# Attention: value products of two neighbouring heads in one set of 512-column passes

### Which function is being tuned?

```python
def _L0_attn_b_ref(x, w_qkv, w_pre, w_post, w_out, b_out):
    ...
    q = apply_rope(q)
    k = apply_rope(k)
    scale = D ** (-0.5)
    dots = jnp.einsum('bhid,bhjd->bhij', q, k) * scale
    dots = jnp.einsum('bhij,gh->bgij', dots, w_pre)
    attn = jax.nn.softmax(dots, axis=-1)
    attn = jnp.einsum('bhij,gh->bgij', attn, w_post)
    out = jnp.einsum('bhij,bhjd->bhid', attn, v)
    out = out.transpose(0, 2, 1, 3).reshape(B, T, E)
    return out @ w_out.T + b_out
```

### Which lines change?

The high and the low parts of the transposed softmax now lie in one tensor each, so that two neighbouring heads can be given to TensorE as one moving operand of 2 x 256 columns. TensorE takes no value products at even turns; at odd turns it takes those of heads m - 1 and m together, into one whole bank. VectorE adds nothing at even turns and both heads at odd ones. The number of columns that pass is the same; the value matmuls are half as many.

```diff
-        HH = [sb(f"HH{n}", [P, CHUNK], F32R) for n in range(5)]
-        HL = [sb(f"HL{n}", [P, CHUNK], F32R) for n in range(5)]
+        HHS, HLS = sb("HHS", [P, 5 * CHUNK], F32R), sb("HLS", [P, 5 * CHUNK], F32R)
+        HH = [HHS[:, n * CHUNK:(n + 1) * CHUNK] for n in range(5)]
+        HL = [HLS[:, n * CHUNK:(n + 1) * CHUNK] for n in range(5)]
...
+        PAIRH, PAIRL = ([S[:, n * 2 * CHUNK:(n + 1) * 2 * CHUNK].rearrange("p (h j i) -> p h j i", h=2, j=TB)
+                         for n in range(RING // 2)] for S in (HHS, HLS))
...
+            def add_head(x, k):
+                acc = OT[:, bass.ts(x // HEADS, T)]
+                dve.wait_ge(SH["pv"], x + 1)
+                dve.wait_ge(SH["acc"], x + 1)
+                nc.vector.scalar_tensor_tensor(acc, bank[4 + k // 2][:, k % 2 * T:(k % 2 + 1) * T],
+                                               WPOST[:, bass.ds(x % HEADS, 1)], acc,
+                                               ALU.mult, ALU.add).then_inc(SH["acc"], 1)
...
-                if live(m):
-                    acc = OT[:, bass.ts(m // HEADS, T)]
-                    dve.wait_ge(SH["pv"], m + 1)
-                    dve.wait_ge(SH["acc"], m + 1)
-                    nc.vector.scalar_tensor_tensor(acc, bank[4 + r % 2][:, 0:T], WPOST[:, bass.ds(m % HEADS, 1)], acc,
-                                                   ALU.mult, ALU.add).then_inc(SH["acc"], 1)
+                if live(m) and r % 2 == 1:
+                    add_head(m - 1, r - 1)
+                    add_head(m, r)
...
-                if live(m):
+                if live(m) and r % 2 == 1:
                     pe.wait_ge(SH["lo"], m + 1)
-                    if r == 0:
+                    if r == 1:
                         pe.wait_ge(SH["vl"], m // HEADS + 1)
                     for j in range(TB):
-                        js, vs = slice(j * T, (j + 1) * T), slice(j * P, (j + 1) * P)
-                        last = split3(j == 0, bank[4 + r % 2][:, 0:T], VH[half][:, vs], VL[half][:, vs],
-                                      PTH[r][:, js], PTL[r][:, js], stop=j == TB - 1)
-                    last.then_inc(SH["pv"], 1)
+                        vs = slice(j * P, (j + 1) * P)
+                        last = split3(j == 0, bank[4 + r // 2].rearrange("p (h i) -> p h i", h=2), VH[half][:, vs],
+                                      VL[half][:, vs], PAIRH[r // 2][:, :, j, :], PAIRL[r // 2][:, :, j, :],
+                                      stop=j == TB - 1)
+                    last.then_inc(SH["pv"], 2)
```

### What does the profiler show before the change?

One profiled execution on the slowest core, in us unless ns is written; L12 is line 12 of the kernel. 1 busy time (PEld: TensorE's weight loads), 2 busy tenths in 40 slices (PEclk: granted clock), 3 DMA queues, 4 the chain that ended last, 5 costly groups with the idle time before them and its releaser, 6 DMA issues.

```text
span 625.6 us, 11811 instructions
## 1 busy us (share of the span) xinstructions
PE 575.5 (92%) x3194; PEld 489.3 (78%) x3194; DVE 500.0 (80%) x1223; ACT 463.3 (74%) x1164; POOL 348.3 (56%) x454
## 2 busy tenths in 40 slices
PE   4778389999999879999999999999999789999996
PEld 3554376877877759999999999999999558787874
DVE  5687978767778878999999999999888687685764
ACT  3988355866655369999999999999999366667653
POOL 3000238777576486555665566555654067775764
PEclk9989769999999999999999999999999899999998
DMA  9000000000000000000000000000000000000001
GB/s 284 10 0 0 1 35 0 2 1 1 1 1 1 0 2 0 0 2 0 0 0 0 0 0 0 0 0 1 0 2 1 1 1 1 0 18 2 17 1 34
DMA packets 8367, 6.49 MB, mean 10 GB/s; under 512 B 1296, under 2 KB 7696, under 8 KB 8336
## 3 DMA queue, kind: packets, MB, share of 16 engines
q1 hardware_dynamic: 7776, 5.67, 3.0%
q10 hardware_dynamic: 560, 0.46, 0.2%
HBM read 5.07 MB, written 1.05 MB: 10 GB/s over the span
## 4 chain that ended last, share of the span: by engine, by line
PE 80%; DVE 8%; ACT 5%; issue 3%; POOL 2%; DMA 1%; POOLq 0%; ACTq 0%; DVEq 0%
PE PS L1529 17%; PE PS L191 16%; PE PS L192 16%; PE PS L193 16%; PE PS L1549 9%; PE PS L1243 1%; PE PS L1380 1%; DVE FW L470 1%; POOL HL L376 1%; DVE stats L458 1%; DMA ID<-ident 1%; DVE F L570 1%; POOL rs L327 1%; PE PS L1437 1%; PE PS L1488 1%
## 5 line engine op out<-in xcount | busy, mean ns | idle before, releaser
L376 POOL TENSOR_TENSOR HL<-F,HH 128x512 fp32r<-128x512 f32 (+1 forms) x104 | 134.6, 1296 | 59.2 <-ACT HH L1132 58.1
L434 POOL TENSOR_TENSOR F<-F,rz 128x256 f32<-128x256 f32 x128 | 78.9, 617 | 101.7 <-DVE rz L869 101.1
L1529 PE MATMUL PS<-F,FW 128*128 (+1 forms) x512 | 131.3, 380 | 0.3 <-issue 0.3
L1203 ACT ACTIVATE F<-PS,nmax 128x256 f32<-128x256 f32 x256 | 120.6, 484 | 3.0 <-DVE nmax L878 3.0
L873 DVE TENSOR_TENSOR HL<-PS,HH 128x512 fp32r<-128x512 f32 x128 | 88.5, 691 | 23.5 <-ACT HH L1198 21.0
L1125 ACT ACTIVATE F<-PS 128x512 f32<-128x512 f32 (+1 forms) x104 | 62.2, 598 | 54.9 <-PE PS L193 53.6
L743 DVE TENSOR_TENSOR F<-F,PS 128x512 f32<-128x512 f32 x88 | 60.2, 685 | 44.9 <-ACT F L1125 35.6
L191 PE MATMUL PS<-HH,VH 128*128 128x256 f32 x256 | 95.8, 374 | 0.2 <-DVE HL L873 0.2
L1529 PEld LDWEIGHTS PS<-F,FW 128*128 128x128 f32 x512 | 87.6, 190 | 7.3 <-issue 0.5
L878 DVE TENSOR_REDUCE nmax<-PS 128x2 f32<-128x512 f32 x128 | 87.1, 681 | 0.2
L1132 ACT CAST HH<-F 128x512 fp32r<-128x512 f32 (+1 forms) x104 | 64.3, 618 | 27.6 <-DVE F L749 27.0
(11 more groups left out here) (192 smaller groups left out, 1191.9 us busy)
## 6 DMA issues: line engine op xcount, KB each, us to landing
X<-x SPq DMA_DIRECT2D x4, 256.0 KB, 5.5
out<-X SPq DMA_DIRECT2D x4, 256.0 KB, 2.3
FW<-w_gate SPq DMA_DIRECT2D x1, 832.0 KB, 6.7
FW<-w_up SPq DMA_DIRECT2D x1, 832.0 KB, 8.4
FW<-w_down SPq DMA_DIRECT2D x1, 832.0 KB, 10.9
FW<-rope SPq DMA_DIRECT2D x1, 512.0 KB, 3.4
WQ<-w_qkv SPq DMA_DIRECT2D x1, 320.0 KB, 3.8
WS<-w_ssm ACTq DMA_DIRECT2D x1, 256.0 KB, 5.7
```

The costliest lines, as they stand in the source:

```text
L376: nc.gpsimd.tensor_tensor(HL[n % 5][r, :], HF[n % 4][r, :], HH[n % 5][r, :].bitcast(F32), ALU.subtract).then_inc(G["lo"], 1)
L434: nc.gpsimd.tensor_tensor(PN[k][:, T:2 * T], PN[k][:, T:2 * T], rz[k][:, 1:2].broadcast_to([P, T]), ALU.mult).then_inc(SH["pn"], 1)
L1203: last = nc.scalar.activation(PN[k][:, i * T:(i + 1) * T], score_bank(k)[:, i * T:(i + 1) * T], ACT.Exp, bias=nmax[k][:, i:i + 1], accum_o ...
L1529: last = nc.tensor.matmul(score_bank(k)[:, i * T:(i + 1) * T], QP[k][:, i * P:(i + 1) * P], KF[:, bass.ts(x // HEADS, T)], start=True, sto ...
```

### How long did it take before?

| | before |
|---|---|
| time, median of 3 runs (lowest to highest) | 627.88 us (627.65 to 628.59) |
| the profiled execution: time, span | 627.39 us, 625.6 us |
| PE, PEld busy | 575.5 us (92%), 489.3 us (78%) |
| DVE, ACT, POOL busy | 500.0 us (80%), 463.3 us (74%), 348.3 us (56%) |
| stretch from 400 to 450 us: PE, DVE, ACT, POOL busy | 50.00, 45.45, 47.50, 29.90 us |
| granted clock in that stretch | 1.00 |
| chain that ended last | PE 80%, DVE 8%, ACT 5% |
| VectorE's add of one head (L884), mean of one | 480 ns, 128 of them |

### What did the forecast say?

TensorE was taken as the attention's bound; 1.0 to 1.5 us gained by longer passes, against 1 to 2 us lost at seven starts and 0.5 to 1 us at the end, nearly cancel: 628.2 us, range 625.0 to 631.5.

### Faster or slower?

Slower: a run takes 2.5% more time than it did.

The kernel after takes 644.01 us (643.13 to 644.68, 4 runs) against 627.96 us before in the same rounds: a ratio of 1.0253, with a 95% interval of 1.0236 to 1.0271. It is 16 us slower. The forecast was 628.2 us, with a range up to 631.5.

A forecast was written before the change was run, and what follows sets the result against it.

The forecast's parts named there:

- TensorE sets the pace: In the attention TensorE is always busy, 2.01 us a turn; the other engines have some tenths of slack in each.
- the long passes save 0.02 us for a pair of heads: Value products: six 512-column matmuls take 1.39 us against 1.41 for twelve of 256; 1.0 to 1.5 us for 64 pairs.
- The rival of an overhead at each change from scores to value products: On TensorE, half of these changes go away, 0.1 us for each pair: 622 us; chance of faster 0.27.
- The step that failed: TensorE's lead of about 1.2 us on the buffers absorbs most of the later end of the value products and adds.
- A term was missing: At a sequence's start, the second add on VectorE was taken to lengthen ScalarE's wait by about 0.4 us.
- The starts of the sequences: ScalarE waits longer for the last add; 0.1 to 0.3 us left at each of seven starts, 1 to 2 us in all.
- the forecast's worst case: The wait at seven starts isn't absorbed; about 0.7 us of each reaches TensorE, with the tail 632.5 us; chance of slower 0.35.
- The tail: At the very end the last pair's products and two adds lie bare before the output projection: 0.5 to 1 us lost.
- The sum: Over the whole kernel the gain and the losses nearly cancel, at about 628.2 us, likeliest no measurable change, chance 0.38.
- Halving the value products' weight loads brought nothing: On TensorE the weight loads of the value products are hidden already, so halving them brings nothing.

### Why was the prediction wrong?

**The cause.** The kernel became 2.5% slower (644.01 against 627.96 us) because the change closed a loop through two engines that is longer than TensorE's own work. A pair of heads now runs: value products 1.27 us, 0.73 us to VectorE's first add, 0.88 us to the second, 0.48 us to the low part of the next pair's softmax, 0.72 us to the next products. That is 4.08 us, and 4.34 us in every second pair, in which the loops' branch falls, on average 4.21 us, where TensorE alone needs 4.0. The loop is longer by so little that several links share the blame: 0.33 us of the second add's 0.88 us is its wait for the first, and 0.14 us is the computing of its address behind that wait. In the last two of the eight sequences the address is a constant, the wait stands, and TensorE was busy for all of the stretch from 452 to 475 us; the whole loss of 14.4 us in the attention's adds fell in the six sequences ahead of them (208.2 against 193.9 us). The first add also starts 1.5 us later (237.7 against 236.2 us). With the wait and the address work of the second add both taken away, by an accumulator of its own at a constant address for the odd heads (their merging left out), the kernel took 630.20 us; with the paired products kept but the adds spread over both turns, and the next sequence's values cast before the adds, it took 627.20 us. Both kept TensorE's new instructions as they were.

**That TensorE sets the pace** was right for the kernel before, where it was busy for all of the stretch from 300 to 350 us. The prediction carried it over to the kernel after without going round the new cycle once. There TensorE was busy for only 47.66 us of that stretch.

**That the long passes save 0.02 us for a pair of heads** held in size. They start 0.23 to 0.24 us apart, the pair takes 3.99 to 4.01 us where the loop has slack, against 4.02 us before, and with the adds spread the ratio was 0.9987 (0.9973 to 1.0000), in keeping with the 1.0 to 1.5 us that were forecast, though too small to be told from nothing by the times. The rival of an overhead at each change from scores to value products, which was to give back 0.1 us for each pair, finds no room in these 0.01 to 0.03 us.

**The step that failed** is that TensorE has 1.2 us of lead on the buffers, so that a later end of the adds is absorbed. The kernel before had it: a low part was done at 426.84 us, 1.19 us before its products began at 428.03 us. There the products of one head took 0.7 us and VectorE's low part for the next stood ahead of the add, so an add had a whole turn more before anything waited for it. In the kernel after the low part of the odd head stands directly behind both adds, and it was done at 438.52 us, 0.05 us before its products at 438.57 us. The steady turns were given no cost at all, and they lost 0.19 us in each pair: 1.5 us in a sequence of eight pairs.

**A term was missing**: the second add needs the result of the first. The prediction took it as 0.4 us, the distance of two VectorE instructions that don't depend on one another. In the kernel after the two starts stood 0.88 us apart. With separate accumulators they stood 0.40 us apart, and where the accumulator's address is a constant 0.73 to 0.75 us: the first's end and its semaphore cost some 0.33 us, and the address registers, computed only behind that wait, some 0.14 us more.

**The starts of the sequences** were named as the danger, with the right mechanism and 0.1 to 0.3 us each, or 0.7 us in the forecast's worst case, for seven starts; ScalarE waits for the adds at six. Its wait for the last add grew from 0.5 to 1.4 us, and as the loop has no slack about 1.0 us of each start was lost: what is left of the 2.54 us that a sequence takes longer (34.75 against 32.21 us) behind the 1.5 us of its steady pairs. With ScalarE's cast waiting for TensorE's transposes and not for the adds, the kernel took 639.26 us: some 4.6 us came back by the ratios (1.0253 and 1.0179).

**The tail** was put at 0.5 to 1 us, for the last pair's products and adds before the output projection. It doesn't show: the last two sequences' adds took 61.0 us, against 61.1 before, and from the last add to the end of the span it was 134.4 us in both. **The sum** is also not quite that of its terms: 1.0 to 1.5 us gained, 1 to 2 and 0.5 to 1 us lost give 627.9 to 629.9 us, with 628.9 in the middle, and not 628.2. That explains nothing of a miss of 16 us.

**That VectorE's throughput is the bound** is the rival that had to be excluded, since its two adds behind one another hold a dead time of 0.4 us. With the products put back into every turn and the adds left in pairs, the kernel took 631.62 us, and VectorE passed pairs in 3.79 and 3.92 us with that dead time in them. It is not the cause, but it took away the means to catch up: that kernel is still 0.6% slower than the kernel before (1.0044 to 1.0080). What of this is VectorE's pace and what is the later end of the adds at the starts was not separated.

**Halving the value products' weight loads brought nothing** that the times show, as forecast: they fell by 384, and where the loop has slack the pair takes 3.99 to 4.01 us against 4.02 us. No run changed the loads alone.

The section "The DRAIN you can't avoid" of the Trainium skill's page "VectorE: DVE Perf Modes" says of a chain of VectorE copies that a semaphore after each "costs nothing extra here". Carried over to an add that also waits for the add ahead of it, this would put the second add at the 0.40 us of independent ones. The trace shows 0.73 us with a constant address and 0.88 us with a computed one. The measurement decides for this case.

The Trainium skill's page "Perfetto Trace Analysis", section "DVE / Act Engine Instruction", says that an instruction's reported end is when its writes are acknowledged, and that its semaphore is seen by all engines only after that. The trace is in keeping with it: the dependent add starts 0.26 us after the end of the first even where nothing is computed in between. How much of the 0.26 us is the semaphore's way, no run here shows.

### What carries over to other kernels?

Before work is batched over two turns, go once round every cycle that passes through the batch: the batched products, all that consumes them, and what stands behind the consumers in the same in-order stream before the next batch may start. Slack that was read off the old order doesn't carry over, since here batching lengthened the cycle on both engines at once. Where such a cycle is close to the bound, two adds into one accumulator should not stand back to back: put other work between them, and take address work out from behind the wait. Keep waits for buffers on the engine that last read them and not on a later consumer.

### What did the runs show of the hardware?

- Two adds on VectorE of 128x256 fp32 start 0.40 us apart when they are independent, 0.73 to 0.75 us when the second waits for the first on a semaphore, and 0.88 us when its address registers are also computed behind that wait.
- The first add of a pair starts 0.73 us after the start of the last value product where its addresses are computed (436.49 - 435.76), and 0.57 to 0.62 us after it in the two sequences with constant addresses. The same register work stood in the kernel before (120 register operations at the adds in both traces), where only 0.4 us of idle time stood ahead of all 128 adds.
- A moving operand of two runs of 256 columns, which start 512 columns apart, ran at the pace of a contiguous 512-column one: 0.23 to 0.24 us a pass, against 3.02 / 13 = 0.232 us in the feed-forward layer, both at a granted clock of 1.00.
